# A Trainium2 mixer kernel: the orders of five engines and the PSUM places of 292 products drawn anew

### What does this kernel compute?

```python
att = softmax(einsum('bhte,bhse->bhts', xw, x_h) / sqrt(d))      # 16 heads, 512 x 512
one_hot = one_hot(argmax(xf @ Wg + bg), 8)                       # expert of each token
h = gelu(einsum('td,edh->eth', xf, W1), approximate=True)
out = einsum('etd,te->td', einsum('eth,ehd->etd', h, W2), one_hot)
...
out = gl * local + gr * rem                                       # window 32, 64 latents
...
for _ in range(2):                                                # window 64, 8 heads of 64
    q, k = rotary_xpos(l2norm(q) * qs, l2norm(k) * ksc)
    x = x + local_attention(q, k, v) @ wo
    h = layernorm(shift_token(x)) @ w1 + b1
    x = x + (a * gelu(g, approximate=False)) @ w2 + b2            # a, g: halves of h
```

### What does the change do?

The change replaces numbers only: STEP, the second row (the times) of every table in TIMES, and the strings in SEATS. The slots, the generators, every instruction and every wait's kind stay, and the opening's tables stay. The order of each engine's instructions changes, and with it the values that waits on shared counters ask for; each product's bank changes too.

```diff
-STEP = 180.102
+STEP = 178.7555
 TIMES = {
         "sync": {
             "b": ((1.3, 2.3),
-                  (51.04818, 52.04818)),
+                  (-0.06161, 0.93839)),
             "f": ((0, 8.1, 14.2),
-                  (-41.95577, -35.8369, -30.77378)),
+                  (-129.22774, -124.54517, -67.15646)),
...
         "gpsimd": {
             "gate": ((0, 1),
-                     (-57.76785, -56.76785)),
+                     (-53.54468, -52.54468)),
             "b": ((0.5, 1.5),
-                  (-18.78003, -17.78003)),
+                  (-44.93433, -43.93433)),
             "f": ((5, 6.5, 10.4, 11.9, 15.8, 17.3, 21.2, 22.7, 47, 70, 71.5, 75.4, 76.9, 80.8, 82.3, 86.2, 87.7),
-                  (-111.16279, -104.28695, -82.68987, -68.00383, -52.00084, -51.18738, -50.7313, -50.26714,
-                   -23.87685, -5.29842, -4.8288, 0.52028, 19.8914, 20.80506, 22.1254, 48.98592, 60.49136)),
+                  (-105.1362, -105.1342, -105.1322, -105.1302, -105.1282, -105.09303, -105.09103, -71.59152,
+                   -51.11616, -36.06597, -30.83073, 2.89103, 4.39212, 6.63283, 40.21067, 45.71253, 45.71453)),
...
         "scalar": {
...
             "feed": ((6.175, 8.3, 8.55, 9.05, 9.55),
-                     (-124.31877, -112.73997, -108.16469, -107.46893, -106.33904)),
+                     (-116.73057, -106.30141, -103.55657, -103.17137, -100.22011)),
             "finish": ((11.2, 12.2),
-                       (-98.06906, -97.06906))},
+                       (-63.94697, -62.94697))},
...
 SEATS = {
...
-    "b": "050234504111500034533154315435550000",
-    "head": "01221103413415325431",
+    "b": "550243503111500034533453305032530452",
+    "head": "32010321541515105430",
...
-    "feed": "033045214"}
+    "feed": "433230540"}
```

More of the change, by code:

```diff
@@ L252 @@
             "b": ((1.3, 2.3),
-                  (51.04818, 52.04818)),
+                  (-0.06161, 0.93839)),
             "head": ((0, 9.5, 12, 17, 29.6),
-                     (-13.55572, 22.639, 40.46466, 46.27433, 58.46796)),
+                     (-13.57442, -10.67782, 21.78004, 34.99895, 45.90457)),
             "f": ((0, 8.1, 14.2),
-                  (-41.95577, -35.8369, -30.77378)),
+                  (-129.22774, -124.54517, -67.15646)),
             "a": ((14, 34, 36, 56, 59, 83),
-                  (-103.46081, -103.45881, -97.04039, -61.756, -57.1256, -35.48245)),
+                  (-137.1201, -124.26509, -119.78701, -106.34444, -91.74503, -67.28961)),
             "finish": ((14.7, 15.7),
-                       (-48.84137, -47.84137))},
+                       (-67.57821, -66.57821))},
         "gpsimd": {
             "gate": ((0, 1),
-                     (-57.76785, -56.76785)),
+                     (-53.54468, -52.54468)),
             "b": ((0.5, 1.5),
-                  (-18.78003, -17.78003)),
+                  (-44.93433, -43.93433)),
             "head": ((1, 2),
[1 row of a table removed]
[1 row of a table added]
             "f": ((5, 6.5, 10.4, 11.9, 15.8, 17.3, 21.2, 22.7, 47, 70, 71.5, 75.4, 76.9, 80.8, 82.3, 86.2, 87.7),
[2 rows of a table removed]
[2 rows of a table added]
             "feed": ((6.8, 7.8),
-                     (-116.27669, -115.27669))},
+                     (-110.06641, -109.06641))},
         "tensor": {
@@ L317 @@
                    101.2, 102, 102.4, 104, 105, 108, 110),
[20 rows of a table removed]
[20 rows of a table added]
             "feed": ((6.05, 6.425, 8.05, 8.55, 8.65, 9.05, 9.15, 9.55, 9.65, 9.7, 10.2, 10.7),
-                     (-123.45677, -118.32088, -111.94441, -108.43958, -108.43758, -108.43558, -107.88901,
-                      -104.35901, -103.77744, -102.5657, -100.63779, -96.80761))},
+                     (-118.53227, -114.11254, -101.92485, -98.84182, -97.89662, -97.52407, -97.52207,
+                      -97.52007, -97.47651, -95.86399, -86.35619, -86.17209))},
         "scalar": {
             "gate": ((112, 113),
[1 row of a table removed]
[1 row of a table added]
             "b": ((1, 2, 2.1, 2.2, 2.3, 2.4, 3, 3.2, 3.4, 6, 7, 7.4, 8, 8.4, 9, 9.4, 10, 10.4, 11, 11.4, 12,
                    12.4, 13, 13.4, 13.6, 14, 14.4, 15, 15.4, 16, 16.4, 17, 17.4, 18.4, 23, 24),
[4 rows of a table removed]
[4 rows of a table added]
             "head": ((4.6, 6.1, 29.05),
[1 row of a table removed]
[1 row of a table added]
             "f": ((1, 1.2, 1.4, 1.6, 1.8, 1.9, 2, 6.4, 6.6, 6.8, 7, 7.2, 7.3, 7.4, 11, 11.2, 11.8, 12, 12.2,
@@ L425 @@
                    98.4, 99.6, 100.8, 102, 103.5, 105, 111),
[10 rows of a table removed]
[10 rows of a table added]
             "feed": ((6.55, 6.8, 7.1, 8.8, 9.3, 9.8, 10.725),
-                     (-117.34283, -116.7413, -114.69475, -107.49325, -106.47296, -104.13016, -98.61513)),
+                     (-112.76509, -111.65438, -110.77237, -103.08967, -101.79345, -99.4833, -77.78949)),
             "finish": ((13.2, 13.4, 13.6),
-                       (-85.7543, -81.99587, -49.48497))}}
+                       (-58.22573, -55.4072, -53.6288))}}
 SEATS = {
-    "a": ("254203542054321042053241510303423411324514003545035030402552035230451350243510500531031024"
-          "3120353102545202400520502353505"),
-    "b": "050234504111500034533154315435550000",
-    "head": "01221103413415325431",
-    "f": ("102451231531052304031214125341452150324254414530140041321435103131243505035235421312352412"
-          "4311012042240200"),
-    "feed": "033045214"}
+    "a": ("154203542054415324103240512302323013124514003554035030102035022530543105243150130531013001"
+          "4532011520531051023103150350342"),
+    "b": "550243503111500034533453305032530452",
+    "head": "32010321541515105430",
+    "f": ("321401341540154325031214124541423451224254512415544510520151430123510545402503420312434212"
+          "4312012042141403"),
+    "feed": "433230540"}
 B_AT = 5
```

### What did one profiled run look like?

How to read it: one execution, slowest core, us unless ns; L and a number is a source line. 1 busy time by engine, 2 the same in 40 slices (tenths; PEclk the granted TensorE clock), 3 DMA queues, 4 the chain that set the end, 5 groups by cost and what they waited for, 6 DMA issues and landing times.

```text
span 3424.5 us, 83892 instructions
## 1 busy us (share of the span) xinstructions
PE 3140.8 (92%) x34202; PEld 1900.2 (55%) x34202; DVE 2438.6 (71%) x4967; ACT 2337.1 (68%) x4800; POOL 1273.1 (37%) x817
## 2 busy tenths in 40 slices
PE   5799799999999999999999999999999999999976
PEld 5268545556564646555565646464555656464644
DVE  6621486868687877868686868778686868787643
ACT  4342277777767776777777677867777777777754
POOL 1146034433333343444333334334443333343343
PEclk8699799999999999999999999999999999999988
DMA  5346200101011111001010111110010101111000
GB/s 152 96 122 175 54 22 23 36 17 41 24 31 34 31 31 34 25 27 31 17 41 24 31 34 31 31 34 25 28 31 17 41 24 34 31 31 31 5 13 4
DMA packets 128412, 133.97 MB, mean 39 GB/s; under 512 B 18004, under 2 KB 110910, under 8 KB 128030
## 3 DMA queue, kind: packets, MB, share of 16 engines
q1 hardware_dynamic: 117872, 98.84, 11.1%
q0 software_dynamic: 10160, 29.76, 3.1%
HBM read 80.98 MB, written 30.28 MB: 32 GB/s over the span
## 4 chain that ended last, share of the span: by engine, by line
PE 53%; DVE 15%; ACT 10%; POOL 7%; issue 4%; DMA 0%; POOLq 0%; ACTq 0%; DVEq 0%
PE bank L2015 5%; PE bank L725 5%; PE bank L1453 4%; PE bank L2059 4%; PE bank L1466 4%; PE bank L2001 3%; DVE turn_f L2188 3%; PE bank L1437 3%; DVE nmax_a L1577 3%; PE bank L1982 2%; POOL turn_f L1930 2%; PE bank L1957 2%; PE bank L1991 2%; POOL y_a L1499 2%; PE bank L2065 2%
## 5 line engine op out<-in xcount | busy, mean ns | idle before, releaser
L1522 ACT ACTIVATE prob_a<-bank 128x512 f32<-128x512 f32 x1024 | 559.2, 603 | 172.0 <-PE bank L1466 165.8
L1577 DVE TENSOR_REDUCE nmax_a<-bank 128x1 f32<-128x512 f32 x768 | 499.4, 685 | 71.4 <-PE bank L1437 64.2
L1924 POOL TENSOR_TENSOR rn<-ss,minus_half 128x16 f32<-128x16 f32 x128 | 392.4, 3065 | 283.7 <-DVE ss L2183 281.8
L1947 POOL TENSOR_TENSOR rs_f<-rs_f,minus_half 128x4 f32<-128x4 f32 x32 | 32.5, 1017 | 1127.5 <-DVE rs_f L1317 1127.5
L1930 POOL TENSOR_TENSOR turn_f<-turn_f 128x512 f32<-128x512 f32 x256 | 324.8, 1289 | 169.9 <-DVE turn_f L2188 169.9
L1466 PE MATMUL bank<-Qst_a,Kst_a 74*128 74x512 bf16 x1024 | 373.4, 389 | 8.4 <-DVE nmax_a L1577 3.1
L2077 ACT ACTIVATE area<-bank 128x512 f32<-128x512 f32 x640 | 347.2, 597 | 49.6 <-PE bank L2015 41.2
L2188 DVE TENSOR_TENSOR turn_f<-area,rotf 128x1024 f32<-128x1024 f32 x256 | 306.2, 1219 | 7.2 <-POOL area L1934 6.2
L1437 PE MATMUL bank<-Kst_a,Qst_a 72*128 72x512 bf16 x768 | 302.3, 394 | 7.0 <-DMA Kst_a<-dk_a 2.4
L1453 PE MATMUL bank<-prob_a,V_a 128*9 128x512 f32 x2048 | 275.4, 610 | 26.1 <-ACT prob_a L1522 25.8
L1934 POOL TENSOR_TENSOR area<-turn_f,rn 128x1024 f32<-128x1024 f32 x128 | 254.6, 1989 | 18.6 <-POOL turn_f L1930 0.4
(11 more groups left out here) (303 smaller groups left out, 7009.6 us busy)
## 6 DMA issues: line engine op xcount, KB each, us to landing
Qst_a<-dq_a SPq DMA_DIRECT2D x192, 96.0 KB
Kst_a<-dk_a SPq DMA_DIRECT2D x192, 96.0 KB
dq_a<-prob_a SPq DMA_DIRECT2D x80, 128.0 KB
dk_a<-prob_a SPq DMA_DIRECT2D x48, 128.0 KB
ys_d<-otok_f SPq DMA_DIRECT2D x39, 128.0 KB
x_a<-in_x_in SPq DMA_DIRECT2D x16, 256.0 KB, 2.9
xn_b<-xn_n SPq DMA_DIRECT2D x16, 256.0 KB, 2.5
x_b<-x_a SPq DMA_DIRECT2D x16, 256.0 KB, 2.9
```

What stands on the lines that cost most here:

```text
L1522: nc.scalar.activation(dst, bk.full(act, product)[0:rows, :], func, **kw).then_inc(a_emptied["act"], 1)
L1577: nc.vector.tensor_reduce(out=nmax_a[:, g, t, j:j + 1], in_=bk.full(dve, f)[:], op=ALU.max, axis=AX.X, negate=True).then_inc(emptied, 1)
L1924: nc.gpsimd.tensor_tensor(rn[:, t % 2], ss[:, t % 2], minus_half[:], ALU.pow).then_inc(f_root, 1)
```

### How fast was the old version?

| | before |
|---|---|
| time, median of 3 runs | 3395.32 us (3394.94 to 3401.74) |
| the profiled execution's own time | 3426.32 us |
| its span in the profile | 3424.5 us |
| mean granted TensorE clock | 0.963 |
| TensorE (PE) busy | 3140.8 us, 92% |
| VectorE (DVE) busy | 2438.6 us, 71% |
| ScalarE (ACT) busy | 2337.1 us, 68% |
| GpSimd (POOL) busy | 1273.1 us, 37% |

### Did it help?

Faster: a run takes 1.6% less time than it did.

The kernel after took 3342.49 us, median of 4 runs (3337.81 to 3345.64), the kernel before 3396.82 us in the same comparison (3394.94 to 3401.74). The ratio is 0.9836, with a 95% interval of 0.9822 to 0.985: 54 us less, clear of noise. The prediction said 3367 us, in a range of 3322 to 3411.

What follows compares the result with a forecast made beforehand. TensorE was taken to bound the steady stages, with only its idle time to win. 3395 less 19 (STEP) less 14 (gathers) gave 3362 us, set to 3367 us for new bank waits; range 3322 to 3411 us.

Steps and rivals of the forecast that it cites:

- TensorE bounds the stages, and only its idle time can be won: Steady stages: TensorE busy 179.3 of 188 us, about 179 a floor; 14 times 8.7 us idle, 122 us at most.
- this miss: Steady stages: trace 187.8 us against old STEP's 180.1, 7.7 us; if unchanged, new STEP's 1.35 us less saves 19 us.
- GpSimd's gathers stand on the chain: Layer 0, before the third tile: issue and gathers take 7.7 us; moved behind the fourth tile, about 14 us won.
- The reloads stay as many: ScalarE's table reloads, 1.28 us each: same count because gelus were grouped before, only places change; no saving counted.
- Fill and drain unchanged: Before and behind the steady stages: time taken as unchanged, no term in the sum.
- The way to the other side: Steady stages: unseen bank waits raise the miss from 7.7 to 10 us, giving 3409 us; slower by over 0.2%: 0.28.
- the sum of 3362 us: Whole kernel: 3395 less 19 (STEP) less 14 (gathers); likeliest set at 3367 us, as gains partly cancel against bank waits.

### Why was the prediction right, and where its sum was not?

The main cause: in the kernel before, TensorE waited 1.3 us in every full stage for a PSUM bank. The product that it was to compute, the second latent scores, had the bank of the product xw, whose reader, a copy on ScalarE, stood behind a table reload of 1.28 us. TensorE's clock fell to half speed (1.2 of 2.4 GHz) right behind that wait in 12 of 14 stages; such a stretch is called a dip here. The change gave the two products different banks. Exchanging banks alone in the kernel before, with no instruction moved, took it from 3395.6 to 3362.7 us; moving the one copy ahead of the reload, from 3399.0 to 3366.9 us; and giving the scores the bank of xw again in the kernel after, with its orders kept, cost 33 us (3342.5 to 3375.8). That is some 33 of the 54 us.

The other 21 or so are put down to many small waits, and this is argued from traces and not shown. Against the kernel before with that copy moved, a stage at full clock of the kernel after has about 1.9 us less idle and 0.5 us less busy time. The waits that are gone or shorter are for banks or results of ScalarE's copies and exponentials: 0.8, 0.5, 0.5, 0.4 and 0.4 us a stage, with about 0.9 us of new ones against them. Of these one was tried: with the wait of 0.8 us taken out beside the moved copy the kernel took 3362.4 us, not clear of the 3366.9 without.

- *TensorE bounds the stages, and only its idle time can be won.* Right in direction; the bound was taken too hard. The 179.3 us "busy" in 188 were not a floor: in a stage at full clock the same instructions are 177.5 us, and 177.0 in the new order. The first 1.8 us are the dips, which stretch busy time; the last 0.5 us no run explains.
- *The stage was 7.7 us longer than the old STEP says; if this miss stays, the new STEP's 1.35 us a stage are won, 19 us in all.* This term was mis-sized. The traced stage fell by 4.4 us on average, 3.2 us of it at full clock, so the miss shrank from 8.0 to 4.9 us (188.1 less 180.1, 183.7 less 178.8). The same STEP and orders with the old bank places took 3567.9 us, so STEP alone tells neither size nor sign.
- *GpSimd's gathers stand on the chain for 7.7 us and cost TensorE 1 us a stage, 14 us.* This step failed. With the gathers moved late in the kernel before, the time was 3398.2 us beside 3399.0, although the third tile's root came 5 us earlier; with them moved early in the kernel after, it was 3341.8 beside the 3342.5 of that kernel as it is. The 7.7 us also hold 1.9 us of GpSimd's own scaling of the second tile (1407.59 to 1409.4 us). The gathers did lie on the chain of waits that ended last, but no matmul in the full stages waited for GpSimd, and TensorE was busy 18.2 of 18.8 us in that window. That GpSimd's share of the chain fell from 7% to 1% was worth nothing: moving the gathers alone took it to 1% as well.
- *The reloads stay as many, only their places change.* The count was right, four of 1.28 us a stage in both. The place was not followed up: the wait of 1.3 us for the copy behind the reload stood in the trace of before, and the sum has no term for it. Nor did the place of the reload itself have to change: in the kernel after the copy still stands behind a reload and eight exponentials, and no matmul waits for it.
- *Clock.* Left out. The stages with a dip take 187.4 to 190.5 us, those without 186.0 to 186.5, so a dip costs about 1.2 to 4 us. Dips are more than half of the 33 us: with the wait gone, stages without a dip are shorter by 0.8 to 1.0 us on average, 11 to 14 us in all, and the other 20 or so are the dips that no longer come.
- *Fill and drain unchanged.* Right: the last part behind the stages takes 242.1 and 242.3 us, and the opening 358.4 us in a second profile of the kernel before, 360.7 in that of the kernel after.
- *The way to the other side, new waits at banks.* Real and large, though not what happened: the new orders with the old bank places took 225 us more than with their own.

So the direction and the range were right, though 28 us less were forecast and 54 came, and the reasons given were in part wrong. The sum had 14 us that were not there and lacked a wait and a clock worth 33; that 3342 still lay in the range of 3322 to 3411 is in good part luck: the range reached 40 us below the sum of 3362 us, for no cause that the prediction named.

What of the clock is shown and what is not: with the wait in place, dips at that place came in 12 of 14 stages of the kernel before, in each of two profiles, and in 5 of 14 of the kernel after with the wait put back; with the wait taken away, by the copy moved or by the banks exchanged, there was none at that place. But the wait is not enough by itself. The two stages of the kernel before without a dip have it too. Another wait of 1.28 us, about 180 us into the same stages, was followed by no dip in any of them, and one of 1.4 us that ended 22 us into the stage, not 17, by none in 14 stages. Why one place brings the clock down and the others do not stays open.

The Trainium skill, page "TensorE: Matmul & The Clock Gate", section "A second HAM failure mode: psum-queue depth-cycling", describes a kernel whose short idles between groups, from cycling through PSUM banks, made the clock go up and down. This case's traces agree in part: behind a wait of 1.34 us for a bank the granted clock was 0.69 in a window of 3.4 us, and 1.00 there once the wait was gone; the waits of 1.28 and 1.4 us elsewhere had no such effect. The Trainium skill, page "ScalarE: Activation LUTs", section "What ACT_TABLE_LOAD costs", gives about 1283 ns for the load and 1380 ns for a drain beside it; the trace agrees on the load (1283 ns) and shows no drain: the copy before it ends at 1504.54 us, the load starts at 1504.56 and the first exponential at 1505.86.

### What carries over to other kernels?

Read which waits stop the engine that bounds the kernel, not which engines lie on the chain: here the gathers stood on the chain, no matmul of the full stages waited for them, and moving them gave nothing. When a matmul waits for the reader of a product that it does not use itself, as here, look whether it waits for the bank; giving it another bank was worth as much here as reordering (33 and 32 us); look for readers that stand behind a table reload, and follow the exchanged bank to its next user. Orders and bank places belong together: here the new orders with the old places took 172 us more than the kernel before, three times what both together gave. The old orders with the new places were not tried.

### What did the runs show of the hardware that was not expected?

A wait of 1.3 us of TensorE was followed by a granted clock at half speed (0.69 and 0.81 on average in two windows of 3.4 us) in 12 of 14 stages of each of two profiles, so that with the clock 1.3 us of waiting cost 2.3 us a stage (33 us over 14). With the wait taken away, by moving the copy or by exchanging banks, 13 and 10 of 14 stages ran at full clock throughout, and the few dips left stood elsewhere. A wait of 1.4 us that ended 22 us into the stage, not 17, and one of 1.28 us at 180 us had no such effect. The other dips tell no more of a rule: the two of the kernel after begin 2.2 and 0.6 us behind idle times of 1.1 and 1.35 us, 52 us into the stage, while one of 1.24 us at that place was followed by none.

ScalarE's table reloads took 1283 ns on average, and the one shown had 0.02 us of idle time on either side.
